# Three layer norms, the gate and the expert mask made chunk by chunk beside attention and experts, in a token mixer on one core

**Trace summary.** The page is one execution under the profiler, slowest core; times in us unless marked ns, Lnnn a source line. Parts: engine busy times, 40 slices in busy tenths (PEclk is TensorE's granted clock), DMA queues, the critical chain, the costliest instruction groups (busy, mean ns, idle before and its releaser), DMA issues.

```text
span 1024.4 us, 10889 instructions
## 1 busy us (share of the span) xinstructions
PE 814.8 (80%) x3738; PEld 506.6 (49%) x3738; DVE 785.1 (77%) x1029; ACT 289.0 (28%) x894; POOL 503.6 (49%) x201
## 2 busy tenths in 40 slices
PE   6989999847996258889899988897979787779472
PEld 6967777644442123445454444454535343445362
DVE  2467777663435736879999989999999999895787
ACT  0146666533443143433221220211111100000231
POOL 2000000010000045899999999999989797832101
PEclk9989999967998557989998898999989998999685
DMA  9400000000000000000000000000000000000001
GB/s 164 61 1 1 1 1 1 1 1 1 0 0 1 0 0 1 1 1 0 1 1 0 1 0 1 1 0 1 0 1 0 1 0 1 0 1 0 0 1 31
DMA packets 17618, 7.09 MB, mean 7 GB/s; under 512 B 10012, under 2 KB 17382, under 8 KB 17574
## 3 DMA queue, kind: packets, MB, share of 16 engines
q1 hardware_dynamic: 10950, 3.95, 2.4%
q10 hardware_dynamic: 6400, 2.41, 1.7%
q0 software_dynamic: 224, 0.14, 0.1%
HBM read 5.71 MB, written 0.79 MB: 6 GB/s over the span
## 4 chain that ended last, share of the span: by engine, by line
DVE 29%; PE 9%; POOL 9%; issue 9%; ACT 2%; DVEq 1%; ACTq 0%; POOLq 0%
PE ps L750 9%; POOL prod L449 6%; DVE prod L1460 5%; DVE ps L1463 5%; DVE ps L1466 5%; DVE prod L1450 4%; POOL xn L476 3%; DVE ps L1429 2%; DVE over L1561 1%; DVE tie L1555 1%; DVE ksum L1419 1%; DVE QE L1473 1%; PE ps L754 1%; ACT hs L706 1%; DVE top L1472 1%
## 5 line engine op out<-in xcount | busy, mean ns | idle before, releaser
L750 PE MATMUL ps<-prod,ident 128*128 128x384 f32 x752 | 281.7, 528 | 73.0 <-DVE prod L1450 73.0
L750 PEld LDWEIGHTS ps<-prod,ident 128*128 128x128 f32 x752 | 149.5, 205 | 202.3 <-issue 71.6
L449 POOL TENSOR_TENSOR prod<-keys 128x2304 f32<-128x2304 f32 (+2 forms) x45 | 203.4, 4534 | 1.2
L1450 DVE TENSOR_TENSOR prod<-values,ps 128x1536 f32<-128x1536 f32 (+1 forms) x102 | 164.1, 1620 | 13.2 <-ACT values L724 6.1
L457 POOL TENSOR_TENSOR prod<-keys,QE 128x1536 f32<-128x1536 f32 (+3 forms) x40 | 118.0, 2960 | 9.8 <-DVE ps L1463 9.7
L1429 DVE TENSOR_REDUCE ps<-prod 128x72 f32<-128x2304 f32 (+2 forms) x45 | 102.8, 2289 | 9.0 <-POOL prod L449 8.8
L419 POOL MEMSET expert_mask<- 128x3072 f32 x1 | 2.7, 2658 | 202.0 <-DVE h L1311 202.0
L750 PE MATMUL ps<-xn,ident 128*128 128x384 f32 x272 | 100.5, 520 | 0.7 <-POOL xn L476 0.7
L440 POOL TENSOR_TENSOR keys<-exp_qk,relu_qk 128x384 f32<-128x384 f32 x16 | 16.1, 1005 | 163.6 <-ACT beta L677 163.6
L750 PE MATMUL ps<-slowT,xT 64*128 64x486 f32 (+3 forms) x224 | 78.2, 608 | 19.3 <-ACT beta L677 18.4
L583 ACT ACTIVATE probs<-ps,negmax 128x192 f32<-128x192 f32 x192 | 78.2, 421 | 44.3 <-DVE negmax L1282 43.9
(11 more groups left out here) (207 smaller groups left out, 1320.4 us busy)
## 6 DMA issues: line engine op xcount, KB each, us to landing
pixels<-in_x_dram ACTq DMA_DIRECT2D x24, 64.0 KB, 8.4
pixels<-in_x_dram SPq DMA_DIRECT2D x24, 64.0 KB, 7.6
out_dram<-h SPq DMA_DIRECT2D x3, 256.0 KB, 2.6
W_raw<-in_L_ffn_W_dram SPq DMA_DIRECT2D x2, 256.0 KB, 11.0
h<-in_txt_dram ACTq DMA_DIRECT2D x2, 128.0 KB, 7.5
h<-in_txt_dram ACTq DMA_DIRECT2D x1, 256.0 KB, 9.4
W_sb<-in_L_ffn_W_dram SPq DMA_DIRECT2D x1, 256.0 KB, 11.6
tokW_raw<-in_L_tok_W_dram SPq DMA_DIRECT2D x1, 192.0 KB, 3.3
```

Of the source, the lines that this page charges most:

```text
L449: pool.tensor_tensor(GRAM_ROWS[m % 2][:, 0:n, :], KK[:, 3 * c:3 * c + n, :], by_unit(KK[:, t, :], n), ALU.mult).then_inc(gram_prod, 1)
L750: return pe.matmul(o, lhsT, rhs, start=start, stop=stop)
L1450: dve.tensor_tensor(by_width(SUM_ROWS[m % 3][:, 0:n, :]), by_width(UU[:, first:first + n, :]), over_width(weights[:, first:first + n, :]), ...
```

**Timings so far.**

| what | before |
|---|---|
| time, median of 3 runs | 1031.18 us (1028.17 to 1032.09) |
| profiled execution, its own time | 1026.27 us |
| its span in the trace | 1024.4 us |
| PE busy | 814.8 us (80%) |
| DVE (VectorE) busy | 785.1 us (77%) |
| POOL (GpSimd) busy | 503.6 us (49%) |
| ACT (ScalarE) busy | 289.0 us (28%) |

**Reference program.**

```python
h = concat(patch_embedding(x), txt)                              # 3072 tokens of 64
h = h + attention(layernorm(h))                                  # 8 heads
h = h + experts(layernorm(h))                                    # below
h = h + fast_weight_rnn(layernorm(h))                            # norms h again with g, b, then a recurrence of 16 steps
h = h + gated_ffn(layernorm(h))                                  # half of the tokens of a sequence

def experts(x):                                                  # 8 experts, the best 2 of each token
    gate = x @ Wg + bg
    mask = one_hot(top_k(gate, 2)).sum(-2)
    hid = gelu(einsum('td,edh->teh', x, W1) + b1)                # 128 hidden, exact gelu
    y = einsum('teh,ehd->ted', hid, W2) + b2
    return einsum('ted,te->td', y, mask)

def fast_weight_rnn(x):
    o = layer_norm(x, ln_g, ln_b)
    qkv = o @ slow_W.T
    ...                                                          # the recurrence
    return x + hs @ out_W.T
```

**Change tried.** For the experts' norm VectorE sums each pair of images as attention finishes it, GpSimd centres, squares and later scales, and the reciprocal square root is an integer guess and three Newton steps on GpSimd (no square root table). Transposed columns, gate, mask and the mask's transpose are made per chunk of four tiles, the first chunk's at the end of attention, the others between the experts' matmuls of the chunk before. The mask is no longer multiplied into the hidden rows: a matmul adds -1e30 to the up-projection of a barred token before the GELU. The up-projection takes plain float32 operands of 64 rows, experts of a pair on the two halves of the rows. The two norms ahead of the recurrence are made by VectorE alone, for one chunk while the experts work on the next, with both roots from the one variance and g and b applied as the transposed rows are copied. The first projection is issued in the last chunk. The loops over chunks are unrolled.

```diff
+            steps = Steps(pool, pool_steps)
+            def newton(y, v, a):
+                for _ in range(3):
+                    steps.then(pool.tensor_tensor(a, y, y, ALU.mult))
+                    steps.then(pool.tensor_tensor(a, a, v, ALU.mult))
+                    steps.then(pool.tensor_scalar(a, a, -0.5, 1.5, ALU.mult, ALU.add))
+                    steps.then(pool.tensor_tensor(y, y, a, ALU.mult))
+            def norm1(p):
+                t = slice(3 * p, 3 * p + 3)
+                pool.wait_ge(sum1_ready, p + 1)
+                steps.then(pool.tensor_scalar(sum1[:, t], sum1[:, t], -1.0 / D, None, ALU.mult))
+                steps.then(pool.tensor_tensor(xn_tok[:, t, :], h[:, t, :], across(sum1[:, t], 3), ALU.add))
+                wait(pool, guess1_ready, p)
+                pool.tensor_tensor(sq1[:, 0:3, :], xn_tok[:, t, :], xn_tok[:, t, :], ALU.mult).then_inc(square1_ready, 1)
+                pool.wait_ge(guess1_ready, p + 1)
+                newton(rstd1[:, t], var1[:, t], half1[:, t])
+                pool.tensor_tensor(xn_tok[:, t, :], xn_tok[:, t, :], across(rstd1[:, t], 3), ALU.mult).then_inc(norm1_ready, 1)
+            pool.wait_ge(x_turned, 2 * FOURS)
+            for p in range(TILES // 3):
+                norm1(p)
...
-                    act.activation(W1s[:, :, :], W1_raw[:, :, :], ACT.Copy).then_inc(split_high, 1)
                     act.wait_ge(wr_set, 1)
                     act.activation(fsplit[:, :], fraw[:, :], ACT.Copy).then_inc(split_high, 1)
+                    act.wait_ge(ld_b2, 4 * 16)
+                    act.activation(b2_split[:, :], b2_raw[:, :], ACT.Copy).then_inc(b2_high, 1)
+                if isinstance(s, int) and s == 3:
+                    act.wait_ge(fold_set, 1)
+                    act.activation(pick[:, :, :], fold[:, 0:EXPERTS].unsqueeze(2).to_broadcast([P, EXPERTS, P]), ACT.Copy, scale=BARRED)\
+                       .then_inc(pick_set, 1)
...
+            for ch in range(CHUNKS):
+                gelus(ch)
...
+            def norm_turn(c):
+                pe.wait_ge(norm1_ready, pairs_of(c))
+                wait(pe, cols_taken, c)
+                for i in range(4):
+                    for half in range(2):
+                        last = mm(ps[D * half:D * half + D, TURN_BANK, P * i:P * i + P], xn_tok[:, 4 * c + i, :], ident[:, :])
+                last.then_inc(x1_turned, 1)
+            def gate_scores(c):
+                if c == 0:
+                    pe.wait_ge(ld_moe, 9 * 16)
+                pe.wait_ge(cols_taken, c + 1)
+                wait(pe, emask_taken, c)
+                for i in range(4):
+                    t0 = P * (4 * c + i)
+                    last = mm(ps[:, MASK_BANK, EXPERTS * i:EXPERTS * i + EXPERTS], x_cols[0:D, t0:t0 + P], fraw[0:D, FWG:FWG + EXPERTS])
+                last.then_inc(gate_ready, 1)
+            def turn_mask(c):
+                pe.wait_ge(mask_ready, c + 1)
+                for i in range(4):
+                    last = tr(ps[:, MASK_BANK, P * i:P * i + P], mask_rows[:, i, :, :])
+                last.then_inc(emask_ready, 1)
...
-            def up(ch, e):
-                mm_split(ps[:, UP_BANKS[e % 4], :], W1s[:, e, :], xTH[:, bass.ds(ch * 512, 512)], xTL[:, bass.ds(ch * 512, 512)])\
-                    .then_inc(up_ready, 1)
-            def spread_mask(ch, e):
-                mm(ps[:, 2 + e % 2, :], pick[:, e, :], expert_mask[:, bass.ds(ch * 512, 512)]).then_inc(spread_ready, 1)
-            def down(ch, pair):
-                if pair == 0:
-                    pe.wait_ge(yT_evac, ch + 1)
-                    mm(ps[:, 4, :], b2_rows[:, :, :], f32(expert_mask[:, bass.ds(ch * 512, 512)]), stop=False)
-                for e in (2 * pair, 2 * pair + 1):
-                    mm(ps[D * (e % 2):D * (e % 2) + D, 4, :], W2_sb[:, e, :], hid[e % 4], start=False, stop=(e >= EXPERTS - 2))\
-                        .then_inc(down_done, 1)
...
+            def up(ch, pair):
+                wait(pe, gelu_done, 8 * ch + 2 * pair - 2)
+                for e in (2 * pair, 2 * pair + 1):
+                    rows_ = slice(D * (e % 2), D * (e % 2) + D)
+                    mm(ps[:, UP_BANKS[e % 4], :], W1_raw[rows_, e, :], x_cols[rows_, 512 * ch:512 * ch + 512], stop=False)
+            def bar(ch, pair):
+                pe.wait_ge(emask_taken, ch + 1)
+                for e in (2 * pair, 2 * pair + 1):
+                    rows_ = slice(D * (e % 2), D * (e % 2) + MASK_ROWS)
+                    mm(ps[:, UP_BANKS[e % 4], :], pick[rows_, e, :], expert_mask[rows_, 512 * ch:512 * ch + 512], start=False)\
+                        .then_inc(up_ready, 1)
+            def down(ch, pair):
+                if pair == 0:
+                    wait(pe, yT_evac, ch)
+                    rows_ = slice(0, D + MASK_ROWS)
+                    mm(ps[0:D, Y_BANK, :], b2_split[rows_, :], expert_mask[rows_, 512 * ch:512 * ch + 512], stop=False)
+                pe.wait_ge(gelu_done, 8 * ch + 2 * pair + 2)
+                for e in (2 * pair, 2 * pair + 1):
+                    mm(ps[D * (e % 2):D * (e % 2) + D, Y_BANK, :], W2_sb[:, e, :], hid[e % 4], start=(e == 1), stop=(e >= EXPERTS - 2))\
+                        .then_inc(down_done, 1)
...
+            turn_mask(0)
+            norm_turn(1)
+            pe.wait_ge(wt2_evac, 6)
+            pe.wait_ge(pick_set, 1)
+            pe.wait_ge(fold_set, 1)
+            pe.wait_ge(b2_low, 1)
+            up(0, 0)
+            bar(0, 0)
+            for ch in range(CHUNKS):
+                for pair in range(4):
+                    to, nxt = (ch, pair + 1) if pair < 3 else (ch + 1, 0)
+                    if to < CHUNKS:
+                        up(to, nxt)
+                    if pair == 3 and ch + 2 < CHUNKS:
+                        norm_turn(ch + 2)
+                    if to < CHUNKS:
+                        bar(to, nxt)
+                    if pair == 0 and ch + 1 < CHUNKS:
+                        gate_scores(ch + 1)
+                    if ch == CHUNKS - 1:
+                        turn_o(pair)
+                    if (ch, pair) == (CHUNKS - 1, 3):
+                        pe.wait_ge(xT_taken, 1)
+                        project(0)
+                    down(ch, pair)
+                    if pair == 1 and ch:
+                        rows(ch - 1)
+                    if pair == 2 and ch + 1 < CHUNKS:
+                        turn_mask(ch + 1)
+            project_rest(0)
+            rows(CHUNKS - 1)
+            turn_o(4)
+            project(1)
+            turn_o(5)
+            project_rest(1)
+            pe.wait_ge(xT_taken, 6)
+            pe.wait_ge(last_added, CHUNKS)
...
+            def sum_pair(p):
+                dve.wait_ge(mix_used, p * 4 + 4)
+                t = bass.ds(p * 3, 3)
+                dve.tensor_reduce(sum1[:, t], h[:, t, :], axis=AXL.X, op=ALU.add).then_inc(sum1_ready, 1)
+            def guess_pair(p):
+                dve.wait_ge(square1_ready, p + 1)
+                t = bass.ds(p * 3, 3)
+                v, y = var1[:, t], rstd1[:, t].bitcast(I32)
+                dve.tensor_reduce(v, sq1[:, 0:3, :], axis=AXL.X, op=ALU.add).then_inc(guess1_step, 1)
+                dve.wait_ge(guess1_step, p * 3 + 1)
+                dve.tensor_scalar(v, v, 1.0 / D, EPS, ALU.mult, ALU.add).then_inc(guess1_step, 1)
+                dve.wait_ge(guess1_step, p * 3 + 2)
+                dve.tensor_scalar(y, v.bitcast(I32), 1, None, ALU.logical_shift_right).then_inc(guess1_step, 1)
+                dve.wait_ge(guess1_step, p * 3 + 3)
+                dve.tensor_scalar(y, y, -1, MAGIC, ALU.mult, ALU.add).then_inc(guess1_ready, 1)
+            def take_cols(c):
+                dve.wait_ge(x1_turned, c + 1)
+                dve.tensor_copy(x_cols[:, 512 * c:512 * c + 512], ps[:, TURN_BANK, :]).then_inc(cols_taken, 1)
+            def choose(c):
+                dve.wait_ge(gate_ready, c + 1)
+                st.then(dve.tensor_tensor(gate[:, :, :], ps[:, MASK_BANK, 0:4 * EXPERTS].rearrange("p (t e) -> p t e", e=EXPERTS),
+                                          bg_sb[:, :].unsqueeze(1).to_broadcast([P, 4, EXPERTS]), ALU.add))
+                for a in range(EXPERTS):
+                    if a:
+                        st.count(dve.tensor_tensor(beats[:, :, a, 0:a], gate[:, :, 0:a],
+                                                   gate[:, :, a:a + 1].to_broadcast([P, 4, a]), ALU.is_ge))
+                    if a < EXPERTS - 1:
+                        st.count(dve.tensor_tensor(beats[:, :, a, a + 1:], gate[:, :, a + 1:],
+                                                   gate[:, :, a:a + 1].to_broadcast([P, 4, EXPERTS - 1 - a]), ALU.is_gt))
+                dve.wait_ge(vec, st.n)
+                st.then(dve.tensor_reduce(mask[:, :, :], beats, axis=AXL.X, op=ALU.add))
+                m = mask[:, :, :].unsqueeze(2).to_broadcast([P, 4, 2, EXPERTS])
+                st.count(dve.tensor_scalar(mask_rows[:, :, :, 0:EXPERTS], m, 2.0, None, ALU.is_ge))
```

(171 more changed lines are left out.)

159 lines of the change are left out of this document (64 added, 95 removed).

**Estimate beforehand.** Attention was taken as TensorE's (102.4 us busy of 110), with TensorE half busy at a low clock behind it. Savings of 33 and 27 less 16 took 44 us off 1031: 987 us, range 966 to 1008.

**After the run.** The kernel now needs 3.0% less time.

The changed kernel takes 999.06 us (median of 4 runs, 997.41 to 1005.25), the kernel before 1030.26 us on the same chip: a ratio of 0.970, 95% interval 0.965 to 0.976, 31 us faster. Two more executions of the changed kernel, on record beside these, took 1003.95 and 992.56 us. The forecast direction came, the size did not: 31 us instead of 44.

What follows compares the result with a forecast made beforehand.

Steps and rivals of the forecast that it cites:

- the forecast had 16: Attention and experts: time given back, plus 3 us in attention and plus 13 us in the experts.
- the stretch ahead of the experts: Last attention add to first mask multiply, 37 us: norm and first mask made beside attention leave about 4, minus 33.
- attention gains 3 us: Attention: 1.3 us more VectorE work per image pair, mostly in idle time, and weight transposes at its tail, plus 3.
- a chunk of the experts takes 15.3 us: Experts, six chunks: each goes from 13.1 us to 15.3, plus 13 us in all.
- a pair of float32 up-projections on the two row halves: Experts' up matmuls in plain float32: a pair of 512 columns is near 1.3 us.
- the mutual waiting of VectorE and TensorE: Experts: each waits for the other within each chunk, 25 us instead of 13, about 1045 us; slower had chance 0.04.
- the norms behind the experts save 27 us: Last expert add to first key reduction, 40 us: last chunk's norm, row matmuls, copy and projection leave about 13, minus 27.
- forecast 13: Experts: plus 13 us over the six chunks, at 15.3 us per chunk.

**Why the prediction was right in direction and too large in size.**

The main cause of the 3.0%: two stretches shrank in which TensorE stood idle or ran at a low clock while norms, gate, mask and their transposes were made (busy 18.8 of 36.6 us at a mean clock of 0.63, and 11.0 of 39.9 us at 0.57). From the last attention add to the first GELU 36.6 us became 5.0, and from the last expert add to the recurrence's first key reduction 39.9 us became 8.1: together 63.5 us in the traces. The loss beside it: 41.5 us came back in attention (10.7) and in the experts (30.8), where the forecast had 16. In one trace pair 20.9 us were left, 31 in the medians, 44 in the forecast.

- **Right: the stretch ahead of the experts.** The forecast took 33 us off it by making norm, gate and mask beside attention; 31.7 went. A kernel with the norm put back behind attention, gate and mask still per chunk, had 24.5 us there: so some 12 of the 36.6 us went without any overlap, because one chunk's transposes, scores and mask stand ahead of the first expert and not all 24 tiles' (from the first transpose to the first GELU 12.5 us instead of 23.7), and 20.6 us more went by overlap (24.5 us became 3.9, both with the copy described below moved up).
- **Mis-sized: attention gains 3 us.** It gained 10.7 us in the trace. GpSimd's and VectorE's norm work beside attention did cost about 3 (from the first to the last score maximum 136.2 us became 139.2), and 1.1 us fell ahead of the first maximum. The missed part is attention's tail: the first chunk's transposes (1.1 us), a 1.7 us wait of TensorE for VectorE's copy, the gate scores (1.0 us) and the transposes of the recurrence's weights (2.5 us), which the forecast had named, stand ahead of the last image's matmuls, and the mean clock of the tail was 0.76 instead of 0.86. From the start of the last score maximum to that of the last add 12.5 us became 19.1. With the norm put back behind attention the tail was 12.5 again, though the weights' transposes still stood in it, at a mean clock of 0.99. So the first overlap is worth about 10 us net (995.5 us with it undone and 985.1 with it, both with the copy of the columns moved up, on two chips; as ratios to the kernel before 0.965 and 0.956), not 20.
- **Mis-sized: a chunk of the experts takes 15.3 us.** Undisturbed it takes 13.9 to 14.0 us, less than forecast and only 0.7 more than before, for 79 TensorE instructions instead of 52. The forecast took 1.3 us for a pair of float32 up-projections on the two row halves; it measured 1.06 us, since the two overlap. Four instructions of 512 columns in that time are 0.52 ns a column; the ten float32 instructions of 256 columns on all 128 rows in the kernel with useless matmuls (below) took 2.36 us, 0.92 ns a column. The Trainium skill, page "TensorE: Matmul & The Clock Gate", section "Part 3: Packing small matmuls — row/col tiling", says that matmuls on different row groups overlap; the trace agrees: 96 such instructions of 768 ns each, 73.7 us in sum, kept TensorE busy for 32.9 us. That the matmul that bars a token is cheaper than the mask multiply it replaced was not tested by itself. And three of six chunks took 17.9, 23.6 and 19.5 us.
- **What the forecast missed there: one copy in the wrong place of a queue.** It had named the mutual waiting of VectorE and TensorE as the way to lose, at 25 us for every chunk, 71 us in all; it came as 6.3 us of waiting, with the clock behind it. VectorE copied the transposed columns behind a 5.9 us norm, TensorE idled 1.7 to 2.3 us before the gate scores, and half clock followed. With the copy moved ahead of the norm, one swap of two calls, chunks 2 to 4 took 14.0 us each at clock 1.00 and the kernel 985.1 us instead of 999.0, both beside 1032.4 us for the kernel before. With five useless matmuls in the idle time instead, they took 16.3 us at clock 1.00, and the kernel 988.7 us. So the clock did not fall because TensorE had more to do, but after it had stood idle. In the traces the swap took 20.3 of the 30.8 us away.
- **Near, for a partly wrong reason: the norms behind the experts save 27 us.** The stretch behind the last expert add fell by 31.8 us, more than forecast. But the forecast left out that transposes, the first projection and ScalarE's table load (1.28 us) then stand in the last chunk: the last expert add came 14.3 us after the one before it (14.6 with the copy moved up), 6.5 us in the kernel before, and 5.7 us with all of this put back behind the experts. With it put back the kernel took 1002.6 us, 17.5 more than with the copy moved up alone. With the norms beside the experts and the last row matmuls ahead of the projection's second half it took 980.4 us (on another chip), and the first key reduction came 6.2 us earlier: with the last rows early in both kernels the overlap is worth near 22 us.
- **Luck in the sum:** with the copy moved up, the time was 47 us below the kernel before in the medians and 45 in the traces, near the forecast 44, but by terms that cancel. In that trace attention took 10.2 us more (forecast 3), the experts 10.5 (forecast 13), of which about 8 are the late last rows and not the chunks, and the stretch behind the last expert add 31.8 us less (forecast 27).
- **Not settled:** why the clock behind the same wait was lower in one trace of the changed kernel (mean 0.66 in chunk 3) than in another (0.82). The two spans differ by 4.8 us, that chunk by 4.2. Nor is it settled why one tail of attention lost its clock and another did not (last section).

**What to carry to other kernels.**

When work is moved beside a busy engine, the engine that takes it has one queue: whatever the bottleneck waits for next (here a 0.7 us copy) must be issued ahead of the long work that nobody waits for yet. Price an overlap by both ends: the stretch that it empties, and the stretch into whose tail the first pieces of the new stage go, since these stand ahead of the old stage's last work. A short idle time of TensorE in a dense stage is to be priced with the clock that may follow it: in the two traces of the changed kernel 6.3 and 6.9 us of waiting cost 19 and 13 us.

**What the runs showed of the hardware that was not expected.**

Half clock after an idle time of about 2 us lasted, in one chunk, much longer than the idle time, and busy work did not end it at once. Windows view of the changed kernel's first trace, behind the 2.28 us wait, which ended at 274.41:

```profile
274.00:291.50 17.50, 17.09 (x47) 7.14 (x49) 3.70 (x22) 2.53 (x4) 0.00 (x0) 0.52 0.00 1
```

TensorE is busy for 17.09 of 17.50 us, the rest being the end of the wait, at a mean clock of 0.52, near 1.2 GHz instead of 2.4, while in the neighbouring chunk 2 an equal wait (2.27 us) left the chunk at a mean of 0.90, against 0.66 for chunk 3 as a whole.

Nor did half clock follow every such wait. In attention's tail TensorE waited 2.05 us for ScalarE in the kernel before and in the one with the norm put back behind attention; the mean clock of the tail was 0.86 in the first and 0.99 in the second.
